# Softmax denominators inverted across 128 partitions instead of on one, by a round trip through DRAM

## The diff under test

The row of 1024 denominators is stored to a DRAM scratch row and loaded back as 128 partitions of 8 values; one reciprocal works on that; the result is stored to the DRAM row from which the broadcast load reads as before. The three transfers before the broadcast are all issued by GpSimd. The small tiles exist twice, one for even and one for odd groups.

```diff
+    rtmp_d = nc.dram_tensor("rtmp_s", [2, 1024], F32, kind="Internal").ap()
...
-    str_prev = [None]
+    str_prev = [None, None]
+    ldw_prev = [None, None]
+    rcw_prev = [None, None]
...
+            dwide = rowf[:, 32 * g2_ : 32 * g2_ + 8]
+            rwide = rowf[:, 32 * g2_ + 8 : 32 * g2_ + 16]
+            st_d = gp_dma(
+                f"pr{g2_}",
+                [(rtmp_d[g2_ : g2_ + 1, :], attnU[64:65, 0:1024])],
+                (uev, ldw_prev[g2_], nm_par2[g2_]),
+                f"std{p}.{gt}",
+            )
+            ld_w = gp_dma(
+                f"pl{g2_}",
+                [(dwide, rtmp_d[g2_ : g2_ + 1, :].rearrange("o (q c) -> (o q) c", q=128))],
+                (st_d, rcw_prev[g2_], nm_par2[g2_]),
+                f"ldw{p}.{gt}",
+            )
+            ldw_prev[g2_] = ld_w
             rc = sch.add(
                 "dve",
-                lambda attnU=attnU: (
-                    v.reciprocal(rowf[0:1, 0:512], attnU[64:65, 0:512]),
-                    v.reciprocal(rowf[0:1, 512:1024], attnU[64:65, 512:1024]),
-                )[-1],
-                (uev, str_prev[0]),
+                lambda dwide=dwide, rwide=rwide: v.reciprocal(rwide, dwide),
+                (ld_w, str_prev[g2_]),
                 f"rc{p}.{gt}",
             )
+            rcw_prev[g2_] = rc
             st_r = gp_dma(
                 f"pr{g2_}",
-                [(r_d[g2_ : g2_ + 1, :], rowf[0:1, 0:1024])],
-                (rc,),
+                [(r_d[g2_ : g2_ + 1, :].rearrange("o (q c) -> (o q) c", q=128), rwide)],
+                (rc, nm_par2[g2_]),
                 f"str{p}.{gt}",
             )
-            str_prev[0] = st_r
+            str_prev[g2_] = st_r
```

## The computation

```python
qkv = hidden_states @ c_attn_kernel.T + c_attn_bias
q, k, v = jnp.split(qkv, 3, axis=2)      # each reshaped to (b, s, 16, 64)
...
scores = jnp.einsum('bqhd,bkhd->bhqk', q * scale, k) + bias
attn_weights = jax.nn.softmax(scores, axis=-1)
attn_output = jnp.einsum('bhqk,bkhd->bqhd', attn_weights, v)
out = attn_output.reshape(b, s, d) @ c_proj_kernel.T + c_proj_bias
...
x = _layernorm(x + attention(x), axis=-1)
x = _layernorm(x + ffn(x), axis=-1)
```

## Baseline

| what | value |
|---|---|
| time, median of 2 runs | 3700.59 us (3693.83 to 3707.34) |
| time of the profiled execution | 3701.16 us |
| its span on the slowest core | 3699.5 us |
| TensorE matmul busy | 2794.5 us (76%) |
| VectorE busy | 1163.1 us (31%) |
| ScalarE busy | 1651.2 us (45%) |
| GpSimd busy | 340.9 us (9%) |
| reciprocals, L689 and L690 | 213.8 + 210.0 us, 64 each |
| granted TensorE clock, dies 0 and 1 | 0.897, 0.895 of full speed |

### Profiler output for the unedited kernel

The page is one execution under the profiler, slowest core; times in us unless marked ns, Lnnn a source line. Parts: engine busy times, 40 slices in busy tenths (PEclk is TensorE's granted clock), DMA queues, the critical chain, the costliest instruction groups (busy, mean ns, idle before and its releaser), DMA issues.

```text
span 3699.5 us, 41754 instructions; the slowest of 8 cores (3673.2 to 3699.5 us)
## 1 busy us (share of the span) xinstructions
PE 2794.5 (76%) x14609; PEld 1226.4 (33%) x14609; DVE 1163.1 (31%) x2200; ACT 1651.2 (45%) x1969; POOL 340.9 (9%) x447
## 2 busy tenths in 40 slices
PE   5777587867677868766867767257579999999997
PEld 2422122312122312112312111123246566666564
DVE  3454353354443354354345353223200000000000
ACT  0046544635644644833644858134423334333333
POOL 1001110010110010110010111101210000000000
PEclk8889888979988988987989989678799999999998
DMA  5200100010010000010010000486561111111110
GB/s 81 35 6 9 26 9 9 7 29 6 9 26 12 7 26 9 6 29 12 7 26 6 9 23 12 95 199 213 196 112 46 47 40 50 37 52 35 53 34 23
DMA packets 71689, 154.60 MB, mean 42 GB/s; under 512 B 9760, under 2 KB 34496, under 8 KB 69440
## 3 DMA queue, kind: packets, MB, share of 16 engines
q0 software_dynamic: 34784, 100.96, 11.1%
q1 hardware_dynamic: 36704, 50.98, 4.8%
HBM read 134.88 MB, written 50.59 MB: 50 GB/s over the span
## 4 chain that ended last, share of the span: by engine, by line
PE 58%; DVE 12%; issue 10%; ACT 9%; DMA 9%; POOL 1%; DVEq 0%; ACTq 0%; SPq 0%; POOLq 0%
PE ps L1284 11%; PE ps L816 11%; PE ps L1233 11%; ACT arena L771 7%; PE ps L741 6%; DVE rowf L690 3%; PE ps L376 3%; DMA arena<-x 3%; PE ps L386 3%; PE ps L952 3%; DVE rowf L689 2%; DMA arena<-w 2%; PE ps L569 2%; PE ps L559 2%; DMA arena<-wqkv 2%
## 5 line engine op out<-in xcount | busy, mean ns | idle before, releaser
L771 ACT ACTIVATE arena<-ps,cbt 128x1024 bf16<-128x1024 f32 x896 | 977.0, 1113 | 637.7 <-PE ps L741 635.4
L816 PE MATMUL ps<-arena 128*65 128x512 bf16 x2304 | 749.3, 409 | 306.1 <-DVE arena L797 173.1
L1233 PE MATMUL ps<-arena 128*128 128x256 bf16 x4096 | 538.5, 275 | 43.5 <-ACT arena L1254 25.3
L1284 PE MATMUL ps<-arena 128*128 128x512 bf16 x2048 | 531.6, 383 | 45.3 <-DVE stats L1346 28.1
L1254 ACT ACTIVATE arena<-ps,b1f 128x256 bf16<-128x256 f32 x512 | 237.8, 474 | 604.9 <-PE ps L1284 570.1
L741 PE MATMUL ps<-arena 64*128 64x512 bf16 x2304 | 474.6, 410 | 0.0
L1233 PEld LDWEIGHTS ps<-arena 128*128 128x128 bf16 x4096 | 402.4, 99 | 210.2 <-issue 61.3
L816 PEld LDWEIGHTS ps<-arena 128*65 128x65 bf16 x2304 | 185.5, 114 | 589.5 <-issue 561.4
L787 ACT ACTIVATE arena<-ps,cbt 128x1024 bf16<-128x1024 f32 (+3 forms) x256 | 200.0, 794 | 329.9 <-PE ps L741 329.7
L1316 DVE SCALAR_TENSOR_TENSOR arena<-ps,arena 128x512 f32<-128x512 f32 x64 | 40.4, 687 | 918.7 <-PE ps L1294 918.7
L741 PEld LDWEIGHTS ps<-arena 64*128 64x128 bf16 x2304 | 110.7, 93 | 518.3 <-issue 518.2
(11 more groups left out here) (98 smaller groups left out, 1781.5 us busy)
## 6 DMA issues: line engine op xcount, KB each, us to landing
rb<-r_s POOLq DMA_DIRECT2D x64, 256.0 KB, 3.4
arena<-x SPq DMA_DIRECT2D x8, 2048.0 KB, 11.6
x_s<-arena POOLq DMA_DIRECT2D x8, 2048.0 KB, 8.3
arena<-x_s SPq DMA_DIRECT2D x16, 1024.0 KB, 6.2
out<-arena POOLq DMA_DIRECT2D x16, 1024.0 KB, 8.3
arena<-x POOLq DMA_DIRECT2D x16, 512.0 KB, 7.7
attn_s<-arena POOLq DMA_DIRECT2D x8, 1024.0 KB, 5.2
arena<-attn_s SPq DMA_DIRECT2D x64, 128.0 KB, 11.4
```

What stands on the lines that cost most here:

```text
L771: return sc.activation(Pb, quad, AF.Exp, bias=cbcol, scale=0.125)
L816: r = t.matmul(PS[0:65, 3072 + 512 * hh : 3584 + 512 * hh], va[:, 65 * (NKT * hh + j) : 65 * (NKT * hh + j) + 65], Pb[:, 512 * hh : 512 * ...
L1233: r = t.matmul(bank(bki)[:, 0:TGC], w1sb[:, FF * fc + 128 * hc : FF * fc + 128 * hc + 128], x2Tt[:, TGC * fc : TGC * fc + TGC], start=(fc ...
L1284: r = t.matmul(bank(2 + 2 * tc + oh), htile[:, 128 * tc : 128 * tc + 128], w2sb[:, 1024 * hc + 512 * oh : 1024 * hc + 512 * oh + 512], sta ...
```

## Timing with the edit

New time over old: 0.952, so faster.

Every kernel here, the one before among them, has executions in which a die ran at a lower clock; all times and ratios below leave those out. The changed kernel then takes 3521.65 us (median of 6, 3519.25 to 3527.9) against 3699.84 us (median of 7, 3693.83 to 3707.34): a ratio of 0.952, 95% interval 0.9507 to 0.9533, so 178 us less.

The account below looks back on a forecast made before the run. The prediction took TensorE's in-order waits for VectorE, blocked by one-partition reciprocals, to bound the attention stage. Gains of 100 us inside pairs plus 15 at ends, 115 off 3700.6, gave 3587 us, 80% between 3545 and 3645.

Parts of the forecast that it names:

- what bounds the stage there: Attention stage: TensorE, in order, waits for VectorE to empty two projection banks; two reciprocals of about 6.6 us block VectorE.
- the pairs' ends hardly move: Last tails of a pair: VectorE's path 15.5 us before, about 13.7 after; 10 us over the pairs, perhaps 5 at stage's end.
- the extra transfers cost nothing inside the pairs: Six inner tails of a pair: GpSimd can issue the two added transfers a whole group before VectorE reaches the reciprocal.
- The forecast's strongest way to the other side: Transfers of 128 packets of 32 bytes land 5 us later than priced; about 110 us in all, time near 3700.
- The short reciprocal: On VectorE, 128 partitions wide: about 0.05 us by a 64th of the elements, under 0.3 with overhead.
- the gain of an inner tail: Tails beside projections: about 34 at 3 to 4.5 us each, 100 to 150 us, of which 100 was taken.
- The forecast's own rows: Profile rows of one inner tail before the change: TensorE stands 4.51 us for VectorE, ScalarE 5.51 us for TensorE.
- waits for exp: Inside the pairs: some of the removed waits return as waits for exp, one reason to take only 100 us.
- the reciprocals' share of the chain: Attention stage: 5.5% and 4.0% of the chain over 2150 us, about 204 us; about 90 at pairs' ends, some 114 inside.

## Afterwards

### Why the forecast was right in direction and too small

The main cause of the measured gain of 178 us is that VectorE no longer does two one-partition reciprocals, 6.6 us in one piece, at the 30 tails that run beside the next pair's projections. With that block put back in the changed kernel, its transfers left as they are, the time went from 3521.65 to 3683.8 us: 162 of the 178.

**Right: what bounds the stage there.** The forecast read that TensorE, in order, stands still when VectorE does not empty the projection banks behind the reciprocals. In the trace before there are 27 such stands inside pairs (at the start of a query group whose units also carry projections), 14 of 4.51 us, 7 of about 3.0 and 6 of about 3.3; together 104 us. After the change the longest wait for these results is 2.0 us.

**Right in size, in part by luck: the pairs' ends hardly move.** The forecast set VectorE's path through the last two tails at 15.5 us before and 13.7 after, and gave the ends 15 us in all. The path measured 15.4 us before; after, VectorE waited 14.3 us, as it took 0.8 us instead of 0.55 until the first tail's store was issued and 2.7 instead of 2.3 from the issue of the wide load to the reciprocal. That is 0.7 us a pair with the two short reciprocals, not 1.8. TensorE's seven stands there shrank more, from 118.3 to 106.9 us, and groups 0 and 1 gave back 14.6 us; with the change at the inner tails alone the kernel took 3538.24 us, 17 more than with all of it. (Two of the forecast's sums are slightly off as written: its terms for the path add to 13.6, and 3700.6 less 115 is 3585.6, not 3587.)

**Right: the extra transfers cost nothing inside the pairs, and the danger from them was not there.** The forecast's strongest way to the other side was that transfers of 128 packets of 32 bytes land 5 us late. The wide load landed in 1.9 us and the wide store in 1.7 us (medians of 64), the 4 KB row stores in 1.6. Nor does the profile count 128 packets for such a transfer: the kernel moved 75787 packets instead of 71689, 32 for each of the 128 added transfers. The Trainium skill, page "DMA: Bandwidth & Descriptors", section "Anatomy of one DMA — SWDGE (gpsimd) path", puts a nearly constant cost of about 2.0 us on any such transfer; these three medians lie 0.1 to 0.4 us below it. The short reciprocal took 0.19 us, where under 0.3 was forecast.

**Wrong: the gain of an inner tail.** The step that failed is "About 34 inner tails run beside projections, at 3 to 4.5 us each", of which 100 us were taken. There are 30, and they gave 159.5 us, 5.3 each. The stands themselves were not priced too low: the waits for VectorE gave 85 us. Two terms were missing beside them, 56 us through the clock and 18 us of waits for weights.

*The clock.* Only the stand was priced, not what TensorE does after it. The stretches of the kernel before around one inner tail (length, busy us of TensorE, its weight loads, VectorE, ScalarE, GpSimd, then granted clock, DMA share, GB/s): full speed, a stand of 4.4 us, and then 4.2 us of dense matmuls at 0.50, which is 1.2 of 2.4 GHz:

```profile
1042.00:1045.40 3.40, 3.25 (x14) 0.87 (x13) 3.37 (x2) 1.41 (x2) 0.00 (x0) 1.00 0.00 0
1045.40:1049.80 4.40, 0.00 (x0) 0.00 (x0) 4.31 (x4) 1.11 (x1) 0.51 (x1) 0.74 0.00 0
1049.80:1054.00 4.20, 4.11 (x11) 0.76 (x11) 1.69 (x3) 1.11 (x1) 0.53 (x2) 0.50 0.21 62
1054.00:1058.00 4.00, 4.00 (x19) 1.27 (x17) 0.67 (x1) 2.23 (x2) 2.52 (x2) 0.96 0.02 5
```

The same place after the change never leaves full speed:

```profile
974.00:978.00 4.00, 3.21 (x14) 0.82 (x12) 2.03 (x4) 2.42 (x3) 0.53 (x1) 1.00 0.19 67
978.00:982.00 4.00, 4.00 (x18) 1.26 (x17) 0.68 (x1) 2.87 (x3) 2.85 (x3) 1.00 0.00 0
```

Over the kernel the same 14609 matmuls took 49.6 us less, over the attention stage 56.5 us less, which is 2.1 us for each of the 27 stands. With the two blocks of VectorE put back they took nearly all of it again. The stage from the first copy of the sums to the last, in the kernel before, the changed one, and the changed one with the blocks put back:

```profile
195.30:2334.80 2139.50, 1561.82 (x6748) 473.59 (x6746) 926.13 (x1463) 1172.73 (x1148) 239.62 (x273) 0.88 0.05 14
195.60:2160.60 1965.00, 1505.33 (x6748) 467.06 (x6746) 530.46 (x1401) 1171.35 (x1148) 302.79 (x399) 0.92 0.06 15
197.50:2315.00 2117.50, 1558.55 (x6748) 475.05 (x6746) 849.04 (x1497) 1171.24 (x1148) 303.80 (x399) 0.89 0.06 14
```

A second experiment bears the sign out: with 12 useless matmuls put into each stand of the kernel before, it did more work and took 0.9% less time (interval 0.5 to 1.3%), 33 us. The forecast's own rows had the hint: the matmul behind the stand took 0.58 us for 512 columns, where the median of its line in that trace is 0.38. The Trainium skill, page "TensorE: Matmul & The Clock Gate", section "HAM oscillation — how this bites in real kernels", describes kernels whose waits throw TensorE back to half its clock again and again, at a price paid on each repetition; the 0.50 rows behind each stand agree.

*A weight load behind the tail.* In three pairs, those whose next pair needs V projections, TensorE waits in group 5 not for VectorE but for the next V weights. GpSimd issues their load in order behind the tail's store, broadcast load and products, and those wait for the reciprocals. The three waits sum to 61.5 us before and 43.4 after, 18 us. The 5.8 us that each of these groups gained look like all others and have another reason: with the two blocks put back behind the short reciprocal, where they delay no transfer, exactly these groups kept their gain.

The ledger of the attention stage, all from the two traces: TensorE's waits for the results behind the reciprocals fell by about 85 us (122.0 to 78.3 for one matmul, and 20.9 and 20.1 to none that is listed for two others), its waits for V weights by 18, its own matmuls took 56 less through the clock. That makes 159 us, against 159.5 inside the pairs. The stands at the pairs' ends gave 11 and the waits for Q and K weights 3 (34.8 to 31.6), which makes 174 of 174. What else moved cancels: waits for exp fell by 10 us, so they did not take anything back as the forecast feared, and waits for the short reciprocal came in with 11.

**Wrong: reading the reciprocals' share of the chain as the bound of the gain.** The forecast took the reciprocals' 9.5% of the chain, 204 us, of which it gave some 114 to the insides of the pairs. That share counts the time up to TensorE's release; matmuls that run slowly afterwards stand in the chain as TensorE's own work.

**What stays open.** The clock's share is 56 us by busy time in the stage and 33 us (interval 18 to 48) by the filled stands. The fillers are not a clean removal: they cost 2.6 us in each of the three groups that wait for V weights, and behind the 1.8 us that they left of the longest stands the clock still fell in 11 of 14 places on one core and in 5 of 14 on another. So it is also open what besides its length decides whether a short stand brings the clock down. And it is open why stands of 2.1 to 3.8 us remain in groups 2 and 4 when the two reciprocals are only set apart.

### What to carry to other kernels

In this kernel the cost of VectorE's side work followed its longest piece, not its sum: one piece of 3.3 us put into each inner tail of the changed kernel cost 31 us in the attention stage (from a single execution), the second behind it 126 us, as the first left TensorE standing 1.4 us and both together 3.4 to 5.5. Price a removed stand as the stand plus what the trace shows of the clock behind it, here 3 to 4.5 us of standing and about 2 us of slow matmuls. And follow the in-order queue of the engine that issues the transfers: in the kernel before, setting the two reciprocals four units apart, which costs no DMA and leaves VectorE as busy as before, gave 3584.14 us, 48 of its 116 us by letting one weight load go ahead of a tail.

### What the runs showed of the hardware that was not expected

- A reciprocal of 512 float32 values on one partition takes 3.34 us (6.5 ns per value); of 8 on each of 128 partitions 0.19 us.
- TensorE's granted clock fell from 1.00 to 0.50 with all 27 stands of 2.9 to 4.5 us between dense matmuls in the kernel before, and with all 27 of 3.4 to 5.5 us when two blocks were put back. Shorter stands did it at some places and not at others: 13 of 14 of 2.68 us, 11 of 14 (one core) and 5 of 14 (another) of 1.82 us, 8 of 14 of 1.41 us, none of 6 of 1.46 to 1.81 us. The fall came as late as 2.1 us after the matmuls had begun again.
- A kernel became 0.9% faster by 12 useless matmuls in each of its short stands.
- Transfers of 4 KB between DRAM and 128 partitions of 32 bytes each landed in 1.7 (store) and 1.9 us (load), within 0.3 us of the same bytes in one row, and counted 32 packets each, not 128.
